# A four-layer network kernel: the beginning joined into one stage, and the layer 3 attention's writes, reads and filling products put in another order

## What was changed

The first stage is gone. Its loads, its constants and its modulation are now inside the first attention stage, with x loaded first and in two parts. The part of `wmod` that the first norm needs is loaded and multiplied before the rest, by products of its 128 x 128 tiles with c in place of the scaling and adding. ScalarE rounds `wv` after the norm and not ahead of it. In layer 3, GpSimd no longer joins the values: ScalarE copies the first half of `vj` from PSUM and the second half in two pieces behind rounds 0 and 1 of the memory's copies. The first write of head 0 stands before `scores(1)`, the first write of head 1 behind it. One filling product stands between the two reads of rounds 1 to 8 and 11, and in rounds 9, 10, 12 and 13 a filling product is moved behind the second write.

```diff
--- before.py
+++ after.py
...
+class FirstModulation:
+    NORM_BANK, REST_BANK = 7, 6
+    NORM = SCALE_A + DB
+    def __init__(self, k, mods, room):
+        self.k, self.mods = k, mods
+        self.norm_w = room[:, 0].rearrange("p (b n) -> p b n", b=DB)
+        self.rest_w = room[:, 1:3].rearrange("p r n -> p (r n)").rearrange("p (b n) -> p b n", b=DB)
+    def load_norm(self, sp):
+        w = self.k.dram["wmod"][0].rearrange("(b p) n -> p b n", p=P)
+        sp.dma_start(self.norm_w, w[:, :, 0:self.NORM * P]).then_inc(self.norm_in, 16)
+    def load_rest(self, sp):
+        w = self.k.dram["wmod"][0].rearrange("(b p) n -> p b n", p=P)
+        sp.dma_start(self.rest_w, w[:, :, self.NORM * P:6 * D]).then_inc(self.rest_in, 16)
+    def on_scalar(self, act):
+        cs = self.mods.cs
+        act.wait_ge(self.c_in, 16)
+        act.activation(cs[:], cs[:], ACT.Silu).then_inc(self.c_ready, 1)
+    def sums(self, pe, w, bank, begin, end):
+        for j in range(begin, end):
+            for b in range(DB):
+                last = pe.matmul(self.k.bank[:, bank, j:j + 1], w[:, b, tile(j - begin)],
+                                 self.mods.cs[:, b:b + 1], start=(b == 0), stop=(b == DB - 1))
+        return last
+    def norm_on_tensor(self, pe):
+        pe.wait_ge(self.c_ready, 1)
+        pe.wait_ge(self.norm_in, 16)
+        self.sums(pe, self.norm_w, self.NORM_BANK, 0, self.NORM).then_inc(self.norm_summed, 1)
+    def rest_on_tensor(self, pe):
+        pe.wait_ge(self.rest_in, 16)
+        self.sums(pe, self.rest_w, self.REST_BANK, self.NORM, 6 * DB).then_inc(self.rest_summed, 1)
+    def norm_on_vector(self, dve):
+        k, step = self.k, self.k.dve_chain
+        dve.wait_ge(self.norm_summed, 1)
+        step.link(dve, dve.tensor_copy(k.mod[:, 0, 0:self.NORM], k.bank[:, self.NORM_BANK, 0:self.NORM]))
+        s = k.mod[:, 0, SCALE_A:SCALE_A + DB]
+        step.link(dve, dve.tensor_scalar(s, s, 1.0, None, ALU.add))
+    def rest_on_vector(self, dve):
+        k, step = self.k, self.k.dve_chain
+        dve.wait_ge(self.rest_summed, 1)
+        step.link(dve, dve.tensor_copy(k.mod[:, 0, self.NORM:6 * DB], k.bank[:, self.REST_BANK, self.NORM:6 * DB]))
+        dve.sem_inc(self.copied, 1)
+        self.mods.turn_into_factors(dve, k.mod[:, 0:1], self.mods.tmp[:, 0:1], (SCALE_B,))
...
-    def on_tensor(self, pe):
+    def on_tensor(self, pe, arrived=None, between=None):
         k, s = self.k, self.s
         for p in range(self.PIECES):
+            if arrived:
+                pe.wait_ge(arrived[p * NCH // self.PIECES], 16)
             for b in range(DB):
                 last = pe.matmul(k.bank[:, p, 0:self.W], k.mean_w[:], self.src[:, b, self.piece(p)], start=(b == 0),
                                  stop=(b == DB - 1))
             last.then_inc(s["mean_ready"], 1)
+        if between:
+            between(pe)
         for p in range(self.PIECES):
             pe.wait_ge(s["squared"], self.at + p + 1)
             for b in range(DB):
                 last = pe.matmul(k.bank[:, p, self.W:2 * self.W], k.mean_w[:], self.sq[:, b, self.piece(p)],
                                  start=(b == 0), stop=(b == DB - 1))
             last.then_inc(s["var_ready"], 1)
-        k.idle_products(pe, 3)
-
-    def on_vector(self, dve):
+        if not between:
+            k.idle_products(pe, 3)
...
-    def on_scalar(self, act):
+    def on_scalar(self, act, between=None):
         k, s, rs = self.k, self.s, self.rs
         act.preload_act_table_set(EXP_LN)
         for p in range(self.PIECES):
             act.wait_ge(s["centered"], self.at + p + 1)
             act.activation(self.sq[:, :, self.piece(p)], self.dst[:, :, self.piece(p)], ACT.Square
                            ).then_inc(s["squared"], 1)
+
+        if between:
+            between(act)
...
+        first = FirstModulation(k, mods, v)
...
+                first.load_c(sp)
+                for c in range(NCH):
+                    sp.dma_start(k.x[:, :, chunk(c)], d["x"].rearrange("(b p) t -> p b t", p=P)[:, :, chunk(c)]
+                                 ).then_inc(x_in[c], 16)
+                first.load_norm(sp)
                 sp.dma_start(w[:, 0], d["l0_wqk"][0].rearrange("(b p) n -> p b n", p=P)).then_inc(w_in[0], 16)
+                first.load_rest(sp)
                 sp.dma_start(wv[:], d["l0_wv"].rearrange("(b p) n -> p b n", p=P)).then_inc(s["v_w_in"], 16)
                 sp.dma_start(wg[:], d["l0_wg"].rearrange("(b p) n -> p b n", p=P)).then_inc(s["v_w_in"], 16)
...
+                constants(k, pool)
...
-                norm.on_tensor(pe)
+                pe.wait_ge(k.shared("means_ready"), 1)
+                norm.on_tensor(pe, x_in, first.norm_on_tensor)
+                first.rest_on_tensor(pe)
+                pe.wait_ge(k.shared("ident_ready"), 1)
...
                 project(0, 0)
+                pe.wait_ge(first.copied, 1)
                 project(1, 0)
...
-                high_parts(0)
-                act.wait_ge(s["v_w_in"], 48)
-                act.activation(wv_hi[:], wv[:], ACT.Identity).then_inc(s["wv_hi_ready"], 1)
-                norm.on_scalar(act)
-                act.preload_act_table_set(EXP_LN)
+                first.on_scalar(act)
+                norm.on_scalar(act, lambda act: high_parts(0))
                 for c in range(NCH):
                     norm.wait(act, c)
                     act.activation(h_hi[:, :, chunk(c)], k.h[:, :, chunk(c)], ACT.Identity
                                    ).then_inc(s["h_hi_ready"], 1)
+                act.wait_ge(s["v_w_in"], 48)
+                act.activation(wv_hi[:], wv[:], ACT.Identity).then_inc(s["wv_hi_ready"], 1)
...
-                norm.on_vector(dve)
+                norm.on_vector(dve, first.norm_on_vector)
                 step = k.dve_chain
                 for c in range(NCH):
                     dve.wait_ge(s["h_hi_ready"], c + 1)
                     dve.tensor_tensor(h_lo[:, :, chunk(c)], k.h[:, :, chunk(c)], h_hi[:, :, chunk(c)].bitcast(F32),
                                       ALU.subtract).then_inc(s["h_split"], 1)
+                first.rest_on_vector(dve)
...
                     if i:
-                        pool.wait_ge(s["v_joined"], i * 2)
+                        pool.wait_ge(s["keys_placed"], i * 4)
                     else:
                         pool.wait_ge(s["probs_zeroed"], 1)
                     for a in range(HP):
                         for c in range(NCH):
                             place_keys(i, a, c)
-                    pool.wait_ge(s["keys_placed"], i * 4 + 4)
-                    pool.wait_ge(s["v_even_copied"], i * 2 + 2)
-                    pool.tensor_copy(vj[EVEN], v[EVEN, :, :, 0, :]).then_inc(s["v_joined"], 1)
-                    pool.wait_ge(s["v_odd_copied"], i * 2 + 2)
-                    pool.wait_ge(s["v_joined"], i * 2 + 1)
-                    pool.tensor_copy(vj[ODD], v[ODD, :, :, 1, :]).then_inc(s["v_joined"], 1)
 
...
                         pe.wait_ge(s["sigma_ready"], i * 8 + (4 * a + 2))
-                        pe.wait_ge(s["v_even_copied"], i * 2 + (a + 1))
                         pe.wait_ge(s["v_odd_copied"], i * 2 + (a + 1))
+                        if a:
+                            pe.wait_ge(s["v_even_copied"], i * 2 + 2)
+                        else:
+                            pe.wait_ge(s["v_joined"], i * 3 + 1)
...
+                    def fill(n, begin, end):
+
+                        if n <= 7 and not first:
+                            project_out(i, OUT_PARTS[n - 1] + begin, min(OUT_PARTS[n - 1] + end, OUT_PARTS[n]))
+                        if n in (9, 10):
+                            local_attention(0, 4 * (n - 9) + begin, 4 * (n - 9) + end)
+                        if n in (12, 13):
+                            local_attention(1, 4 * (n - 12) + begin, 4 * (n - 12) + end)
+                        if n in (8, 11):
+                            turn_probs((n - 8) // 3, 2 * begin, 2 * end)
+
+                    def between_reads(n):
+                        if n <= 8 or n == 11:
+                            fill(n, 0, 1)
+
                     def before_writes(n):
-                        if n <= 7 and not first:
-                            project_out(i, OUT_PARTS[n - 1], OUT_PARTS[n] - 2)
-                        if n in (8, 11):
-                            turn_probs((n - 8) // 3, 0, 4)
-                        if n in (9, 10):
-                            local_attention(0, 4 * (n - 9), 4 * (n - 9) + 3)
-                        if n in (12, 13):
-                            local_attention(1, 4 * (n - 12), 4 * (n - 12) + 3)
+                        if n <= 4:
+                            fill(n, 1, 3)
+                        elif n <= 8 or n == 11:
+                            fill(n, 1, 2)
+                        elif n <= 13:
+                            fill(n, 0, 2)
                         if n == 14:
                             turn_reads(i, 0, 0, LAST)
```

(86 more changed lines are left out.)

11 lines of the change are left out of this document (6 added, 5 removed).

## The computation

```python
mod = (silu(c) @ wmod).reshape(1, 6, 1, 256)          # sa, ca, ga, sb, cb, gb
h = layernorm(x) * (1 + ca) + sa
x = x + ga * attention(h)                              # then the same with cb, sb, gb and the ffn
```

```python
mem, z = 0, ones / 128
for q, k, v in segments:                               # of 64 tokens, each head by itself
    att_dot = softmax(mask(q @ k.T / sqrt(128))) @ v
    att_mem = (elu(q) + 1) @ mem / ((elu(q) + 1) @ z)
    delta   = v - (elu(k) + 1) @ mem / ((elu(k) + 1) @ z)
    mem     = mem + (elu(k) + 1).T @ delta
    z       = z + sum(elu(k) + 1)
    out     = (beta * att_mem + (1 - beta) * att_dot) @ Wo
```

## Baseline

| what | value |
|---|---|
| median of 3 runs | 1802.05 us |
| the profiled execution: time, span | 1810.02 us, 1808.2 us |
| mean granted TensorE clock, as a share of full speed | 0.911 |
| TensorE (PE) busy | 1600.4 us, 89% |
| VectorE (DVE) busy | 1002.3 us, 55% |
| ScalarE (ACT) busy | 803.6 us, 44% |
| GpSimd (POOL) busy | 413.5 us, 23% |
| L2670 `read_memory`, PE | 480 records, 102.6 us, mean 318 ns |
| L2658 `write_memory`, PE | 480 records, 98.4 us, mean 296 ns |

### Profiler output for the unedited kernel

One profiled execution on the slowest core, in us unless ns is written; L12 is line 12 of the kernel. 1 busy time (PEld: TensorE's weight loads), 2 busy tenths in 40 slices (PEclk: granted clock), 3 DMA queues, 4 the chain that ended last, 5 costly groups with the idle time before them and its releaser, 6 DMA issues. The chain is left out here.

```text
span 1808.2 us, 27168 instructions
## 1 busy us (share of the span) xinstructions
PE 1600.4 (89%) x8877; PEld 1263.2 (70%) x8878; DVE 1002.3 (55%) x2336; ACT 803.6 (44%) x1766; POOL 413.5 (23%) x420
## 2 busy tenths in 40 slices
PE   4999996997739999887878988989999999999897
PEld 3777655774627888665644876867888888888665
DVE  2277336243554544312656354566777777777576
ACT  3577353343324455300775443344544445544443
POOL 2400011112056665464100212231101111011000
PEclk9999995998859999855999998997999999999999
DMA  3000030133424555433000115330000000000100
GB/s 122 13 18 1 1 149 9 35 90 85 199 106 146 167 168 165 128 93 108 15 1 9 44 36 131 90 96 18 18 1 17 17 17 17 0 17 0 46 0 23
DMA packets 55628, 109.34 MB, mean 60 GB/s; under 512 B 9905, under 2 KB 37425, under 8 KB 53914
## 3 DMA queue, kind: packets, MB, share of 16 engines
q1 hardware_dynamic: 45330, 82.10, 14.3%
q0 software_dynamic: 9168, 25.05, 5.1%
q10 hardware_dynamic: 1040, 1.05, 0.2%
HBM read 89.39 MB, written 18.78 MB: 60 GB/s over the span
## 5 line engine op out<-in xcount | busy, mean ns | idle before, releaser
L1681 POOL DMA_INDIRECT h_modulated<-l1f_rows,ln_rstd x127 | 121.0, 953 | 82.2 <-PE bank L1748 55.7
L2808 ACT ACTIVATE l_mem<-bank 128x129 f32<-128x129 f32 x240 | 66.2, 279 | 158.7 <-PE bank L2658 158.7
L2545 POOL COPY l_sg<-l_keys 128x512 f32<-128x512 f32 x32 | 24.3, 760 | 370.4 <-DVE l_keys L2918 370.4
L2670 PE MATMUL bank<-l_mem,l_sg 128*128 128x129 f32 x480 | 102.6, 318 | 2.5 <-ACT l_mem L2808 0.5
L2658 PE MATMUL bank<-l_dr,l_nkt 128*128 128x129 f32 x480 | 98.4, 296 | 7.2 <-DVE l_dr L2963 6.7
L1761 PE MATMUL bank<-l1f_up,l1f_wt 128*128 x508 | 104.6, 329 | 0.0
L1804 PE MATMUL bank<-l1f_wt,ln_square 128*128 128x128 f32 x256 | 72.8, 448 | 23.2 <-DMA ln_square<-l1f_y_rows,l1f_back_at 15.8
L1966 DVE COPY l1f_wt<-bank 128x256 f32<-128x256 f32 x127 | 53.9, 425 | 65.3 <-PE bank L1748 48.9
L2670 PEld LDWEIGHTS bank<-l_mem,l_sg 128*128 128x128 f32 x480 | 73.3, 195 | 22.7 <-ACT l_mem L2808 5.3
L2963 DVE SCALAR_TENSOR_TENSOR l_dr<-bank,l_inv,l_v 128x128 f32<-128x128 f32 x240 | 84.3, 351 | 8.5
L1775 PE MATMUL bank<-l1f_down,ln_rstd 96*128 x254 | 87.5, 426 | 1.3 <-ACT ln_rstd L1847 0.9
(11 more groups left out here) (614 smaller groups left out, 4368.4 us busy)
## 6 DMA issues: line engine op xcount, KB each, us to landing
l1f_y_rows<-h_modulated SPq DMA_DIRECT2D x127, 128.0 KB
l1f_up<-in_l1f_up SPq DMA_DIRECT2D x8, 1536.0 KB
l_w<-in_l_w SPq DMA_DIRECT2D x9, 768.0 KB, 4.4
wmod<-in_wmod SPq DMA_DIRECT2D x4, 1536.0 KB, 10.1
l1f_down<-in_l1f_down SPq DMA_DIRECT2D x4, 1536.0 KB, 21.9
l2e_w<-in_l2f_win SPq DMA_DIRECT2D x14, 256.0 KB, 2.8
l_w<-in_l_wqk SPq DMA_DIRECT2D x8, 256.0 KB, 2.7
l0m_w<-in_l0f_win SPq DMA_DIRECT2D x8, 256.0 KB, 2.7
```

Source lines behind the costliest of these rows:

```text
L1681: pool.indirect_dma_start(xg[:, i % GETS], None, table, bass.IndirectOffsetOnAxis(ap=listing[:, i:i + 1], axis=0)).then_inc(got[i % GETS], 16)
L2670: pe.matmul(k.bank[:, READ + a, 0:W1], sg[:, a, n // 2, at:at + 2, :], mem[:, a, n % 2, 0:W1], start=True, stop=True).then_inc(s["read_rea ...
L2808: act.activation(mem[:, a, (n + 1) % 2, 0:W1], k.bank[:, MEM + a, 0:W1], ACT.Identity).then_inc(s["mem_copied"], 1)
```

## Timing with the edit

New time over old: 0.9715, so faster.

The changed kernel takes 1748.36 us (median of four runs, 1745.57 to 1754.33) beside 1800.28 us for the kernel before in the same measurement: a ratio of 0.9715, with a 95% interval of 0.9683 to 0.9746. A second measurement of the same two kernels gave 1750.23 and 1795.75 us, a ratio of 0.9733 (0.9707 to 0.9758). (The ratios are those on record; they are not simply the quotient of the two medians, which is 0.9747 here.) The gain is thus 45 to 52 us; 35 us had been forecast.

The account below looks back on a forecast made before the run. A chain of loads and stage borders was taken to bound the beginning, nearly all TensorE layer 3's loop. 1802 - 13 (beginning) - 25 (layer 3's eight pairs) = 1764 us; predicted 1765 us, range 1750 to 1782 us.

Parts of the forecast that it names:

- the beginning: Kernel start up to the first projection: projection expected at about 34 us in place of 47.40, 13 us gained.
- the modulation's products: Between means and variances and again ahead of the gates: expected to add some 8 to 10 us at the slow early clock.
- x arrive at 6 to 8 us: Kernel start: the means were to start when x is in, at 6 to 8 us in place of 23.92.
- ScalarE's wait on the values' weights: Path of 23.5 us from means to first projection: expected to lose some 5 us of this wait.
- Layer 3: the sum: Layer 3's attention loop: 3.3 us a pair, less in the first, so 25 us for eight pairs.
- The first pair: First of eight pairs in layer 3's attention: expected to gain less than the 3.3 us of the others.
- The first round of a later pair: Layer 3: 0.73 us wait for a delta; earlier write and GpSimd off VectorE's memory path to give about 0.8 us.
- The moved and added filling products: Layer 3, per pair: 1.4 us in rounds 9, 10, 12, 13 together; 1.1 us in rounds 1 to 8 and 11.
- the loop of read, delta, write and copy: Layer 3, rounds 1 to 8 and 11: limits the gain from filling between reads to 0.1 to 0.2 us each.
- The feared case: Layer 3: joining copies delay rounds 0 and 1's memory copies 2 us a pair, clock falls: 1810 us; slower 0.03.

## Afterwards

### Why the prediction was wrong

**The outcome and its main cause.** The change made the kernel 45 to 52 us faster, and 35 us had been forecast (1765 us, range 1750 to 1782). The gain comes from two places of like size. Layer 0's attention, with all that stood ahead of it, went from 231.4 and 231.5 us to 209.5 and 210.8 us in the two profiles of each kernel: with the separate first stage gone and x loaded first, TensorE takes x up 18.67 us earlier (5.25 us in place of 23.92), and its path from there to the first projection is 2.38 us shorter. Layer 3's attention lost some 26 us: 2.78 us in each later pair of heads, and 6.9 us in the first one. No other stage moved by more than 3 us, and two profiles of one kernel differ by up to 3.6 us in such a stage (layer 1's experts apart, of which below). With the beginning alone changed the kernel took 1779.85 us beside 1795.59, and with layer 3 alone 1771.36 us.

**The step that failed: the beginning, put at 13 us, measured 21, above all by its price for the modulation's products.** The prediction let x arrive at 6 to 8 us, took 5 us off the path of 23.5 us for ScalarE's wait on the values' weights, and added 8 to 10 us for the modulation's products "at the slow early clock". The last term was the one most wrong. From start to start, TensorE's path from the means to the first projection was, in us:

| | before | after |
|---|---|---|
| products of the means | 5.28 | 6.15 |
| modulation, what the first norm needs | - | 1.70 |
| idle, waiting for the squares | 5.68 | 0 |
| products of the variances | 6.46 | 3.54 |
| three idle products; after, the rest of the modulation | 2.57 | 3.49 |
| gates' products | 3.49 | 6.22 |
| sum | 23.48 | 21.10 |

The modulation's products cost 5.2 us and not 8 to 10, and 2.57 us of idle products went to make room for them. They were charged at a clock that they no longer had. In the kernel before they were TensorE's first work, 24 records in 5.28 us, one every 0.21 to 0.22 us; 48 at that rate would be some 10 us (an estimate from this row). In the kernel after they stand behind the products of the means. The means' records start every 0.43 us up to 10.50 us and every 0.21 to 0.25 us behind it, where the trace's first record of the clock (from 10.55 us, 1.00) begins; the modulation's 48 records then took 1.84 and 3.63 us, one every 0.11 us. (The clock column reads 1.00 ahead of 10.55 us too, but the trace has no clock record there; the spacing tells.)

The wait was nearly right in itself, 5.68 us of idle TensorE for the 5 us forecast. What the prediction had no term for is the clock behind it: it fell to 0.50 at 33.96 us, during the wait, and the sixteen records of the variances ran 2.9 us longer than in the kernel after. On the other side the gates' products, which no term touched, ran at 0.50 in the kernel after and took 2.7 us more. With the weights' rounding put back ahead of the norm in the kernel after, and nothing else altered, the first projection moved from 26.4 to 36.2 us and the stage grew from 210.8 to 220.8 us: 5.69 us of idle TensorE, and 3.9 us by which the products behind it ran slower.

Of the 18.67 us by which x is taken up earlier, the order of the loads gives 4.9 us (with x loaded last the means and the projection came that much later). The other 14 us or so are left to the removed stage, with its barrier and its scaling and adding ahead of the products; removing it was not tried by itself.

**Layer 3: the sum held by luck, its terms did not.** 25 us had been forecast, and the eight pairs gave 26.4, because the first pair gained 5 us more than its share of the forecast and the later ones half a us less each. Three differences hide in that. "Joins" are the copies that bring the values of two heads together in one tile; GpSimd made them before the change.

- The first pair was expected to gain less than the others, having no output projection to fill with. It gained most, 6.9 us of 60.56. In the kernel before, the granted clock fell to 0.50 in it, right after the wait of round 1, and rounds 3 to 7 took 2.61 to 2.71 us in place of 1.99 to 2.09. With GpSimd's joins put back the first pair took 60.5 us; with four idle products in the wait beside the same joins it took 57.0 us, at a granted clock of 1.00. The prediction had no term for a clock that rises.
- The first round of a later pair was expected to give 0.8 us, and with the way into it gave 1.6 (0.94 in the round, 0.68 ahead of it). The named cause was right: GpSimd's copies stretched one VectorE operation from 0.69 to 2.26 us. With those copies put back a later pair took 1.5 us more. With the second scores ahead of the first writes it took 0.6 us more.
- The moved and added filling products were expected to give 1.4 us in rounds 9, 10, 12 and 13 and 1.1 us in the rest. The four rounds gave 0.46 (9.57 to 9.11 us) and rounds 2 to 8 and 11 about 0.6 us. Rounds 5 to 8 stayed at 2.04 us. That this is the loop of read, delta, write and copy is borne out by the first pair of the kernel after, whose rounds 2 to 7 have no filling products at all and still took 1.99 to 2.09 us. So more room for TensorE changes nothing there. The prediction had named that limit but had let each of them gain a little all the same.

Round 9 even grew, from 2.32 to 2.40 us, and the filling products are not to blame. With the new filling products and GpSimd's joins it took 2.25 us, with the old ones and ScalarE's joins 2.49 us. The probabilities' copy ends 0.75 to 0.76 us behind the round's first read in all of these kernels, but the product that needs it starts 0.99 us behind the read where ScalarE joins, and 0.80 or 0.81 us behind it where GpSimd does. Where ScalarE joins, the trace shows TensorE passing two further semaphore waits in that gap, one after the other; where GpSimd does, they are passed earlier. Why they come late is not shown.

Undoing joins, fillings and scores one at a time costs 1.5, 1.5 and 0.6 us per later pair, more than the 2.78 us that all three give together. They overlap: while GpSimd still joined, the filling products and the order of the scores together gave 1.3 us (56.68 to 55.38), and with the joins moved, undone one at a time, 2.1 us.

**The other side.** The feared case was that ScalarE's three copies would hold up the memory's copies and that a denser loop would lower the granted clock. The copies behind rounds 0 and 1 take 1.04 and 1.05 us each, and the rounds right behind them did not grow (rounds 1 to 3: 2.22, 2.04 and 2.05 us); only round 9 pays the 0.15 us told above. The mean granted clock did not fall: 0.911 and 0.917 in the two profiles before, 0.918 and 0.919 after.

**What is left.** Against the 1795.7 us of the second measurement the full change gains 45.5 us, against the 1800.28 us of the first one 52. The difference lies within the spread of the kernel before, whose timed runs lie between 1788.72 and 1804.02 us. Its first profile had also 14 us too much in layer 1's experts (378.1 us, and 363.7 us when the same kernel was profiled again), which no part of the change touches.

### What to carry to other kernels

A wait of TensorE can cost twice, once by itself and once by the granted clock behind it (here 5.69 and 3.9 us), so price a wait, and a first turn of a loop that is slower than the others, with the clock's column beside it. Work that is moved takes the clock of its new place: the modulation's products cost half as much each behind the means as they had at the very start. Where GpSimd and VectorE work out of SBUF at the same time, look for VectorE operations that last longer than their equals; here GpSimd's copies, put back, cost 17 us over the eight pairs, more than the old order of the filling products (11 us; in the timed medians 14 to 16 and 7 to 9 us). A round that the loop of dependences sets doesn't get shorter by better filling, so no gain is to be booked for it.

### What the runs showed of the hardware

Long rows of narrow products (1 or 8 columns) are followed by a fall of the granted clock although TensorE counts as busy all the time. Windows of the kernel after:

```profile
17.00:20.00 3.00, 3.00 (x29) 3.00 (x29) 2.78 (x8) 2.81 (x7) 0.00 (x0) 1.00 0.36 117
20.00:23.00 3.00, 3.00 (x20) 3.00 (x19) 2.44 (x3) 3.00 (x3) 0.00 (x0) 0.63 0.01 3
23.00:26.00 3.00, 3.00 (x16) 3.00 (x15) 2.86 (x3) 0.21 (x1) 2.72 (x1) 0.50 0.00 0
26.00:29.00 3.00, 3.00 (x9) 2.48 (x9) 2.79 (x7) 0.00 (x0) 1.84 (x1) 0.50 0.00 0
```

(Columns: start:end, length, busy time of PE, PEld, DVE, ACT and POOL, the granted clock, the DMA share and GB/s.) From 16.64 to 26.35 us TensorE executes 64 such records without a pause, and the granted clock goes from 1.00 (2.4 GHz) to 0.50 (1.2 GHz) at 20.79 us and stays there into the projections. In the kernel before, the gates' 32 records alone (43.91 to 47.40 us) were followed by a fall at 47.62 us. With the first projection put ahead of them the same 64 records were followed by the same fall, at 29 to 32 us; with four wide idle products among the first 32 and the projections between the rest, there was none, and the longest row was 16 narrow records in 1.85 us. A wait had the same effect: 5.06 us of idleness ahead of the projection there, and in layer 3's first pair, with the joins put back, 1.75 us followed by rounds with few products (TensorE was busy for 4.01 of the 6 us around the wait). In a later pair the same late delta came (round 1 took 3.84 us with the joins put back) and the rounds behind it, full of filling products, kept 2.04 us.

The second thing is how a shared path shows: VectorE's operation isn't slowed in proportion. It lasts 2.26 us and ends 0.53 to 0.54 us after GpSimd's copy does, in each of the eight pairs of the kernel before and of the kernel with the joins put back.
